# Moving the last weight splits to VectorE and reordering the passage from shared to routed tiles

**Trace summary.** One profiled execution on the slowest core, in us unless ns is written; L12 is line 12 of the kernel. 1 busy time (PEld: TensorE's weight loads), 2 busy tenths in 40 slices (PEclk: granted clock), 3 DMA queues, 4 the chain that ended last, 5 costly groups with the idle time before them and its releaser, 6 DMA issues. The chain is left out here.

```text
span 557.6 us, 14828 instructions
## 1 busy us (share of the span) xinstructions
PE 512.9 (92%) x4757; PEld 424.7 (76%) x4757; DVE 321.5 (58%) x904; ACT 306.7 (55%) x581; POOL 290.8 (52%) x242
## 2 busy tenths in 40 slices
PE   4898988899999999997889899999999999999991
PEld 3466777688888888886667689888897888988880
DVE  4788998789897878878535234323342333233330
ACT  3889896777887675754234344444443443444440
POOL 3547776768786775858022434443533533434444
PEclk9899999999999999999999999999999999999997
DMA  8698857969794947514565765745748547345543
GB/s 270 190 191 179 180 152 127 192 183 199 187 205 134 199 125 160 155 70 135 139 114 79 96 106 69 101 70 74 107 60 88 77 60 92 49 71 78 69 50 38
DMA packets 139350, 68.54 MB, mean 123 GB/s; under 512 B 114608, under 2 KB 132336, under 8 KB 139280
## 3 DMA queue, kind: packets, MB, share of 16 engines
q1 hardware_dynamic: 126128, 48.84, 43.5%
q0 software_dynamic: 13152, 18.76, 19.7%
HBM read 19.46 MB, written 23.08 MB: 76 GB/s over the span
## 5 line engine op out<-in xcount | busy, mean ns | idle before, releaser
L2216 PE MATMUL bank<-xn2t,w 128*128 128x256 f16 x1608 | 184.5, 273 | 3.3 <-issue 2.0
L2216 PEld LDWEIGHTS bank<-xn2t,w 128*128 (+1 forms) x1608 | 155.6, 98 | 24.8 <-issue 2.3
L1661 DVE SCALAR_TENSOR_TENSOR th<-th,bank 128x512 f32<-128x512 f32 x83 | 56.8, 685 | 74.5 <-ACT th L998 68.2
L998 ACT ACTIVATE th<-bank 128x512 f32<-128x512 f32 x83 | 49.4, 596 | 77.3 <-PE bank L2216 62.4
L2240 PE MATMUL bank<-w,h 128*128 (+1 forms) x768 | 91.0, 273 | 0.0
L2240 PEld LDWEIGHTS bank<-w,h 128*128 128x128 f16 x768 | 74.6, 98 | 8.9
L871 POOL DMA_INDIRECT out<-p,wm x28 | 44.5, 1590 | 65.9 <-ACT p L1331 26.6
L1478 DVE TENSOR_TENSOR h<-th,h 128x512 f16<-128x512 f32 (+1 forms) x69 | 49.3, 715 | 40.9 <-ACT h L948 40.0
L948 ACT ACTIVATE h<-th 128x512 f16<-128x512 f32 (+1 forms) x69 | 42.9, 622 | 47.3 <-DVE th L1661 38.7
L739 POOL TENSOR_TENSOR w<-wst,w 128x768 f16<-128x768 f32 x36 | 59.1, 1645 | 16.6 <-ACT w L948 16.2
L763 POOL DMA_INDIRECT rows<-xrow,sidx x56 | 57.9, 1033 | 17.0 <-issue 13.3
(11 more groups left out here) (186 smaller groups left out, 793.0 us busy)
## 6 DMA issues: line engine op xcount, KB each, us to landing
wst<-w_all SPq DMA_DIRECT2D x36, 384.0 KB
x<-x SPq DMA_DIRECT2D x8, 512.0 KB, 6.1
out<-x SPq DMA_DIRECT2D x8, 512.0 KB
rows<-xrow POOLq DMA_DIRECT2D x1, 1192.5 KB, 7.2
rows<-xrow,sidx POOLq DMA_INDIRECT x56
out<-p,wm POOLq DMA_INDIRECT x28
xn2t<-rows SPq DMA_TRANSPOSE x26
wm<-rows SPq DMA_DIRECT2D x26, 9.0 KB, 2.2
```

The source lines that it names most:

```text
L998: a.activation(th[:, half * 512:(half + 1) * 512], G[half][:, :], *gate_fn(t)).then_inc(f_tanh, 1)
L1661: d.scalar_tensor_tensor(out=tb, in0=tb, scalar=1.0 / WS if by_silu(t) else 0.5 / (WS * WS), in1=U[half][:, :], op0=ALU.mult, op1=ALU.mult ...
L2216: ins = mm(dst, w_ap(j, ws, m * MAT + k * I + (2 * half + i) * P, P), moving(ms * KD + k), start=(cnt == 0), stop=(cnt == 3 * KD - 1))
```

**Timings so far.**

| what | value |
|---|---|
| time, median of 3 (lowest, highest) | 554.63 us (553.48, 555.42) |
| the profiled execution: its time, its span | 559.31 us, 557.6 us |
| granted TensorE clock | 0.99 of full speed |
| TensorE busy | 512.9 us (92% of the span) |
| VectorE busy | 321.5 us (58%) |
| ScalarE busy | 306.7 us (55%) |
| GpSimd busy | 290.8 us (52%) |

**Task.**

```python
x = x + attn(layernorm(x), Wq, Wk, Wv)                   # causal, one head
y = layernorm(x)
shared = (silu(y @ shared_gate.T) * (y @ shared_up.T)) @ shared_down.T
scores, indices = top_k(sigmoid(y @ router_w.T + routing_bias), 2)
scores = scores / sum(scores)
g = silu(einsum('th,ehi->tei', y, gate_w))
u = einsum('th,ehi->tei', y, up_w)
combined = einsum('tei,eih,te->th', g * u, down_w, w)    # w: scores at indices, else 0
x = x + shared + combined
```

**Patch.** The down products of tiles 13 and 15 go to a second bank (PT0), and the waits for the first bank are changed accordingly. GpSimd issues all scatters of batch 6 ahead of those of batch 7, and waits for tile 12's `add_shared` ahead of the last four. The low parts of weight pieces 32 to 35 are computed by VectorE. VectorE's table of quads comes after tile 15's first `ffn_up`, and `add_shared(13)` after tile 15's first low part. ScalarE handles the second half of tile 15 after the last two weight pieces.

```diff
+        def y_bank(t):
+            return PT0 if t in (SHARED - 3, SHARED - 1) else Y
...
@@ GpSimd
             pool.wait_ge(lg_mm, B)
-            scatter(6, 4, 6)
+            scatter(6, 4, 8)
             scatter(7, 0, 4)
-            scatter(6, 6, 8)
-            w_low(32)
-            w_low(33)
+            pool.wait_ge(y_read, 13)
             scatter(7, 4, 8)
-            w_low(34)
-            w_low(35)
@@ ScalarE
             split_h(14, 0)
+            split_h(14, 1)
             tanh(15, 0)
-            split_h(14, 1)
-            tanh(15, 1)
             split_h(15, 0)
-            split_h(15, 1)
             w_scale(34)
             w_high(34)
             w_scale(35)
             w_high(35)
+            tanh(15, 1)
+            split_h(15, 1)
@@ VectorE
+            def last_w_low(g):
+                c = g - E * CHUNKS
+                dve.wait_ge(w_lo, g)
+                dve.wait_ge(w_hi, g + 1)
+                low(w_ap(E, 1, c * CH, CH), wst[:, (g % 2) * CH:(g % 2 + 1) * CH],
+                    w_ap(E, 0, c * CH, CH)).then_inc(w_lo, 1)
...
-                d.scalar_tensor_tensor(out=o, in0=Y[:, :], scalar=1.0 / WS, in1=o, op0=ALU.mult,
+                d.scalar_tensor_tensor(out=o, in0=y_bank(t)[:, :], scalar=1.0 / WS, in1=o, op0=ALU.mult,
...
             add_shared(11)
-            ffn_gate(14, 0)
             ffn_up(14, 0)
             ffn_low(13, 1)
-            table_of_quads()
+            last_w_low(32)
+            last_w_low(33)
             add_shared(12)
-            ffn_gate(14, 1)
             ffn_up(14, 1)
             ffn_low(14, 0)
+            ffn_low(14, 1)
+            ffn_up(15, 0)
+            table_of_quads()
+            ffn_low(15, 0)
             add_shared(13)
-            ffn_low(14, 1)
-            ffn_gate(15, 0)
-            ffn_up(15, 0)
-            ffn_gate(15, 1)
+            last_w_low(34)
             ffn_up(15, 1)
-            ffn_low(15, 0)
+            last_w_low(35)
             ffn_low(15, 1)
             add_shared(14)
             table_of_singles()
@@ TensorE, shared_down
-                    wait(pe, y_read, t)
+                    if t == SHARED - 3:
+                        pe.wait_ge(lg_read, B)
+                    wait(pe, y_read, t - 1 if t >= SHARED - 3 else t)
                 for half in range(first, last):
-                    down_half(t, half, 0, Y)
+                    down_half(t, half, 0, y_bank(t))
```

**Estimate beforehand.** TensorE was taken to bound the kernel at the passage from shared tiles to routed rows. TensorE's side and the table's side together give about 2.8 us: 554.63 - 2.8 = 551.8 us, between 549.6 and 554.8.

**After the run.** Run time stayed within half a per cent, down by 0.45%.

The changed kernel took 551.61 us (median of 22 runs), the kernel before 554.75 us (22 runs as well): a ratio of 0.9955 (95% interval 0.9935 to 0.9975), about 2.5 us less (1.4 to 3.6) by the ratio; the two medians lie 3.1 us apart.

What follows compares the result with a forecast made beforehand.

Steps and rivals of the forecast that it cites:

- the later of two ends: Start of the products on single rows: set by VectorE's table of singles (written at 268.49 us) or TensorE's arrival, whichever is later.
- TensorE's side: Passage from shared tiles to routed rows: TensorE gains 2.9 to 4 us less the 1.17 us it can spare.
- The table's side: VectorE's table of singles: shorter and perhaps started earlier, so the singles start 2.6 to 3.2 us earlier.
- the table shrinks by about 2.6 us: VectorE's table of singles, 261.46 to 268.49 us: loses about 2.6 us once VectorE does GpSimd's weight subtractions.
- VectorE takes over four subtractions at no cost: VectorE before the table: four subtractions of about 1.0 us each, against 2.2 us less stretching and two done while waiting.
- the table starts about half a microsecond earlier: Start of VectorE's table of singles: about the same time as before, perhaps half a microsecond earlier.
- the second bank takes 2.9 us of waits away: TensorE's down products of tiles 13 and 15: their two waits for the one output bank, together 2.9 us, go.
- weights and scatters ending earlier shrink the gap of 2.0 us: Before the first routed gate and up product: the 2.0 us gap may shrink; about half of it is needed at most.
- the gain reaches the end: Behind the passage TensorE is nearly always busy, so the gain of about 2.8 us should reach the kernel's end.
- The way to the other side: VectorE releases tile 15's down product last, table of singles 3 to 4 us later: about 556.5 us; slower by over 0.3%: 0.12.

**Why the prediction was right.**

The forecast was 551.8 us, 2.8 us less; measured were 551.61 us and 2.5 us less (1.4 to 3.6).

The main cause: GpSimd no longer subtracts weights beside VectorE in the last stretch of the shared stage. With only the four subtractions put back on GpSimd, the changed kernel took 556.38 us (1.0038 of the kernel before, 1.0003 to 1.0073; the change has 0.9955, 0.9935 to 0.9975). With only the four subtractions replaced by writes of zeros in the kernel before, it took 550.34 us, 0.9868 (0.9827 to 0.9909) of the kernel before timed beside it on another chip, without any new order and without the second bank.

- That the later of two ends, the table of singles or TensorE, sets the routed stage: right. With two extra subtractions of GpSimd beside the table, which nobody waits for, the table took 7.19 us in place of 4.45, and the first single rows came 2.72 us later. The time was 553.29 us, 2.4 us over the changed kernel with one bank, timed beside it, and 1.7 us over the changed kernel itself, timed apart (0.9975, 0.9954 to 0.9995, which overlaps the change's interval). TensorE's side was put too low: the 1.17 us that it waited for the single rows was taken off its gain of 2.9 to 4 us, but it adds to it. TensorE was ready for them at 271.79 us before, so 2.9 to 4 us sooner is 4.1 to 5.2 us ahead of the 272.96 us at which they were multiplied. The table's side is the smaller and gave the forecast, so the number does not change.
- That the table shrinks by about 2.6 us: right, 7.03 to 4.45 us in the two traces. In the one trace of the old VectorE order with only the second bank it took 8.06 us: one operation on 8 numbers waited for both subtractions, 3.76 us. So the stretch is 2.6 to 3.6 us in the traces.
- That VectorE takes over four subtractions at no cost, and the table starts about half a microsecond earlier: the size of the subtractions was right (0.93 to 0.98 us each), the start was not. The table started 1.86 us earlier in the two traces, but only because VectorE stood idle for 2.63 us ahead of tile 12's add (the one that empties the bank) in the trace of before. Two other traces with that order (the second bank alone, zeros for the subtractions) have no such idle time and start the table 13.9 us after tile 12's down product; the changed kernel starts it after 14.31 us, 0.4 us later, so in the new order 3.8 us of additional subtractions cost no more than that. (VectorE's slack is there without the idle stretch too: in these two traces it waits 2.85 and 2.86 us a little later, for tile 13's down product.) Against the trace with the second bank alone its table ends about 3.2 us earlier (18.76 against 21.97 us), at the upper end of the 2.6 to 3.2 forecast.
- That the second bank takes 2.9 us of waits away so that TensorE is there in time: the waits went, and TensorE was ready 1.42 us ahead of the rows, but the term was mis-sized. 1.4 us of it, tile 13's, went with the one idle stretch of VectorE: with zeros for the subtractions, and order and bank as before, only tile 15 waited, 0.8 us. With a single bank in the changed kernel TensorE waited 1.1 us and the kernel took 550.9 us, no more than with two. The bank alone gave 0.9979 (0.995 to 1.0007), which is not clear of nothing and does not rule out a gain of up to 2.8 us. The sum did not lean on it.
- That weights and scatters ending earlier shrink the gap of 2.0 us before the first routed product: right in direction (0.09 us). It is the scatters: with their old order in the changed kernel that product came 2.7 us later, 2.8 us after TensorE was ready. No loss shows in the end (549.93 us, 0.9846 of the kernel before on the other chip), for TensorE then waited less behind it, for transposed rows.
- That the gain reaches the end because TensorE is nearly always busy behind it: this step missed in part. The two profiled executions were 4.87 us apart at the first single rows and 3.78 us at the last product. Both waited 2.35 us for the fourth single unit's transposed rows; in the changed kernel the granted clock then fell to 0.60 and 0.54 for 4 us, and 36 matmuls took 1.72 us longer; its lead was 5.16 us ahead of them and 3.49 us behind them. So the 2.5 us measured are not one term that ran through to the end: the passage gained more than forecast in these two traces, and what came behind it, the slow matmuls above all, gave a part back.
- The way to the other side, VectorE too full and the table 3 to 4 us late, at 556.5 us: its own terms give less, 554.63 plus 3 to 4 less 2.6 of stretching, 555.0 to 556.0 us. It didn't come by the new work, but it did by the old: with GpSimd's subtractions back in the new order the table began 19.52 us after tile 12's down product, 5.2 us later than in the changed kernel. The new order depends on the moved weights.

The Trainium skill, page "SBUF — State Buffer", section "Who interferes with whom", states that a VectorE instruction with two inputs in SBUF contends with a GpSimd instruction that reads SBUF, not with one that only writes it. The traces agree: beside reading subtractions such operations took 3.76 and 1.49 us for 0.15, beside a write of zeros 0.15 us. The section adds that tensor_scalar, under conditions on its operands, can enter a mode that holds the port pair shared with GpSimd. In the kernel before a tensor_scalar took 1.49 us beside a subtraction, and beside the second write of zeros one took 0.55 us, where others took 0.15 to 0.16; in which mode they ran no run here shows.

What stays open: why the kernel before took 557.61 us on the chip on which the kernels with zeros and with the old scatter order were timed, and 554.57 us on the other. The changed kernel was not timed beside these two, so how they rank against it to a microsecond or two is not known. Open is also what left VectorE idle for 2.63 us once.

**What to carry to other kernels.**

When a chain of tiny VectorE operations sets the start of a stage, look for GpSimd instructions that read SBUF beside it: an operation of 0.15 us waited out two of them, 3.76 us. So moving a 1.6 us GpSimd subtraction to VectorE at 1 us can shorten VectorE's chain. Before counting a wait of one trace as a gain, see whether it stands in a second trace with the same order. A wait that is taken away ahead of DMA-fed work may come back as another wait, so judge by a mark far behind the change as well.

**What the runs showed of the hardware.**

- VectorE's wait beside GpSimd has two forms: two operations held for one subtraction each (1.49 and 1.56 us beside a pair of 3.26 us), or a single one held for both (3.76 and 3.85 us beside 3.24 and 3.23 us).
- The fourth single unit's transposing DMA starts close to a pair of GpSimd's accumulating scatters. In eight traces, TensorE's product on it came 5.9 to 6.3 us after it was issued where it was issued 0.4 to 0.6 us after the first scatter of the pair (four traces, before and after among them), and 3.6 to 4.2 us where it was issued 1.1 us after it or later (four traces). The two go together in eight traces; no run moved one against the other alone, so a cause is not shown. Timeline of the changed kernel, then of the one with the old scatter order:

```profile
301.03 1.56 POOL L871 DMA_INDIRECT out<-p,wm  x1 [3.36 <-DMA out<-tt,wm]
...
301.60 1.24 SPq L587 DMA_TRANSPOSE v<-xnrow  x1
...
307.54 1.92 PE L2574 MATMUL bank<-w,v 128*128 x12 [2.35 <-DMA v<-xnrow]
```

```profile
301.77 1.56 POOL L872 DMA_INDIRECT out<-p,wm  x1 [3.19 <-DMA out<-tt,wm]
...
302.93 1.24 SPq L587 DMA_TRANSPOSE v<-xnrow  x1
...
307.09 1.52 PE L2575 MATMUL bank<-w,v 128*128 x12 [0.57 <-DMA v<-xnrow]
```

- After waits of 3.82, 4.10 and 5.23 us TensorE's next matmuls were slow every time (24 in 5.30, 12 in 4.45, 48 in 7.64 us, in place of 2.78, 2.76 and 5.41), with a granted clock of 0.50 to 0.57 over their first 4 us, so at or near the lower level of 1.2 GHz. After waits of 2.3 to 2.8 us they were slow in some (48 in 7.08 us after 2.77; 12 in 2.72 us after 2.70; 1.72 us lost after 2.35) and not in others (48 in 5.41 us after 2.33; 12 in 1.47 us after 2.35 and after 2.72). No rule comes out of these traces.
- From the start of the last scatter to SyncE's fetch of the scattered rows passed 2.7 to 3.0 us in seven traces, and 4.3 to 4.6 us more to TensorE's first product on them in the four of these where TensorE had been waiting for over 1 us.
